# Group averages ahead of the terms, GpSimd work in halves, and a quantizer's last periods moved to VectorE

## The edit

In the quantizer's five last periods everything that GpSimd and ScalarE did for the one-hots, and GpSimd's settling of the residuals and its products, is issued by VectorE; the final subtractions from X are interleaved with them; TensorE waits on a new semaphore there. In stage four the group averages are issued ahead of TensorE's terms of an item pair, the first pair of them at i = 2 and 4 (they stood behind those of i = 2 and 3) and the second at i = 5 and 6. GpSimd's row differences, second differences and additions of an output are each made in two halves, the differences at items 3 and 9, the additions at items 6 and 12 of the following even pass (they stood behind item 19 of the odd pass).

```diff
--- before.py
+++ after.py
@@ -48,6 +48,7 @@
 FAR = ("pool", "act", "act", "act")
 KEPT = 4
 DRAIN = 5
+LATE_HOTS = (G - 2 + G, G - 2 + G + 2 * G)
 LOWEST = -3.0e38
 
 
@@ -149,6 +150,7 @@
         s_side = sem("side")
         s_sign = sem("sign")
         s_signed = sem("signed")
+        s_last = sem("last_onehots")
         s_out = sem("out")
         s_later = sem("later_weights")
         s_alone = sem("alone")
@@ -290,7 +292,11 @@
                     if k == 0 and mid:
 
                         v, vi, vp = mid
-                        pe.wait_ge(s_near, START + v * G + G)
+                        if scoring or w == ALL:
+                            pe.wait_ge(s_near, START + v * G + G)
+                        else:
+                            pe.wait_ge(s_near, START + (ALL - 2) * G + 2)
+                            pe.wait_ge(s_last, START + LATE_HOTS[v - (ALL - 2)])
                         if vi == 0:
                             pe.wait_ge(s_pick_slot[vp], START + (16 if use is None else (use + (1 - vp)) * 16))
                         if not isinstance(v, int) or v > 0:
@@ -301,8 +307,9 @@
                         pick(vi, vp, 0, 0)
                     if k == 1 and mid:
                         v, vi, vp = mid
-                        for e in FARS:
-                            pe.wait_ge(s_far[e], START + v * len(FARS[e]) + len(FARS[e]))
+                        if scoring or w == ALL:
+                            for e in FARS:
+                                pe.wait_ge(s_far[e], START + v * len(FARS[e]) + len(FARS[e]))
                         pick(vi, vp, 0, 1).then_inc(s_steps, 1)
                     if k >= 2 and early:
                         v, vi, vp = early
@@ -396,7 +403,7 @@
                             act.wait_ge(s_res, START + v + UNITS)
                         nc.scalar.activation(signed[:], ps[:, PICK, :], ACT.Sign,
                                              bias=const["minus_tiny"][:]).then_inc(s_sign, 1)
-                    if fresh:
+                    if fresh and scoring:
                         v, vi, vp = fresh
                         if k % 2:
                             far(v, vi, k // 2)
@@ -481,7 +488,7 @@
                 if early:
                     near(early[0], early[1], 1)
 
-            periods(pool, period, DRAIN)
+            periods(pool, period, 0)
 
         @block.vector
         def _(dve):
@@ -583,11 +590,57 @@
                     if isinstance(w, int) and w < 2:
                         late_quarters(w, k)
 
-            periods(dve, period, DRAIN)
-            for i in range(UNITS):
+            def hot(v, i, g, c):
+
+                dve.wait_ge(s_ib, START + v * G + (g + 1))
+                nc.vector.tensor_scalar(onehot[:, i % 2, g, c, :], ib16[:, i % 2, g, :], iota[:, c:c + 1], None,
+                                        ALU.is_equal).then_inc(s_last, 1)
+
+            def settle(v, i):
+
+                dve.wait_ge(s_sign, START + v + 1)
+                nc.vector.tensor_tensor(signed[:], signed[:], step[:, i % KEPT, :], ALU.mult).then_inc(s_signed, 1)
+                dve.wait_ge(s_signed, START + v + 1)
+                nc.vector.tensor_tensor(res[:, i, :], res[:, i, :], signed[:], ALU.subtract).then_inc(s_res, 1)
+
+            def leave(i):
+
                 dve.wait_ge(s_res, START + ALL + i + 1)
                 xi = X[:, i * HALF:(i + 1) * HALF]
                 nc.vector.tensor_tensor(xi, xi, res[:, i, :], ALU.subtract).then_inc(s_out, 1)
+
+            def drain(w, i, scoring, par, use):
+                if scoring:
+                    return period(w, i, scoring, par, use)
+                early, fresh, mid, done = (back(w, i, par, n) for n in (1, 2, 3, 5))
+                if early:
+                    dve.wait_ge(s_top, START + early[0] * TILES + TILES)
+                    dve.sem_inc(s_alone, 1)
+                    find(early[1], SLOTS - 1)
+                if fresh:
+                    v, vi, vp = fresh
+                    for g in range(2 if early else 0, G):
+                        hot(v, vi, g, 0)
+                    for g in range(G):
+                        hot(v, vi, g, 1)
+                if done:
+                    settle(done[0], done[1])
+                if i == 0:
+                    for e in range(UNITS - DRAIN):
+                        leave(e)
+                if mid:
+                    v, vi, vp = mid
+                    dve.wait_ge(s_middle, START + v + 1)
+                    nc.vector.tensor_tensor(res[:, vi, :], res[:, vi, :], ps[:, PICK, :],
+                                            ALU.add).then_inc(s_off, 1)
+                    dve.wait_ge(s_off, START + v + 1)
+                    dve.wait_ge(s_product, START + v)
+                    nc.vector.tensor_tensor(product[:, vi % 2, :], res[:, vi, :], step[:, vi % KEPT, :],
+                                            ALU.mult).then_inc(s_product, 1)
+                if done:
+                    leave(done[1])
+
+            periods(dve, drain, DRAIN)
             dve.wait_ge(s_out, START + UNITS)
 
 
@@ -1190,6 +1243,7 @@
 SNAKE = 9
 MID = SNAKE // 2
 EPITCH = W + 2 * MID
+CUT = EPITCH // 2
 OFFC = SNAKE + 1
 POINTS = [k for d in range(1, MID + 1) for k in (MID - d, MID + d)]
 ITEMS = [(3, 0), (5, 0), (2, 0), (6, 0), (2, 1), (1, 0), (6, 1), (7, 0), (1, 1), (1, 2), (0, 0), (7, 1), (7, 2), (8, 0),
@@ -1310,7 +1364,7 @@
             for j in range(J):
                 columns(j)
             for j in range(J):
-                sp.wait_ge(s_out, START + j + 1)
+                sp.wait_ge(s_out, START + 2 * (j + 1))
                 for g in range(G):
                     sp.dma_start(out[J * g + j].rearrange("c h w -> c (h w)"),
                                  X[C * g:C * g + C, HW * j:HW * (j + 1)]).then_inc(s_store, 16)
@@ -1408,6 +1462,12 @@
                     if i == 0 and p == 0:
                         for c in range(CUMS, 2 * CUMS):
                             running_sum(p, c)
+                    if h == 1 and j + 1 < J and i in (2, 4):
+                        group_average(0, j + 1, i // 2 - 1)
+                    if h == 1 and j and i in (5, 6):
+                        if i == 5 and j + 1 < J:
+                            pe.wait_ge(s_gstd[0], START + j + 2)
+                        group_average(1, j - 1, i - 5)
                     terms(p, i)
                     if i == 0 and h == 0 and j:
                         pe.wait_ge(s_edge, START + 4 * (j + 1))
@@ -1434,14 +1494,6 @@
                     else:
                         if i < 5:
                             own_rows(p, i)
-                        if j + 1 < J and i in (2, 3):
-                            group_average(0, j + 1, i - 2)
-                        if j and i == 5:
-                            if j + 1 < J:
-                                pe.wait_ge(s_gstd[0], START + j + 2)
-                            group_average(1, j - 1, 0)
-                        if j and i == 6:
-                            group_average(1, j - 1, 1)
                         if i == 7:
                             if j:
                                 pe.wait_ge(s_gstd[1], START + j)
@@ -1505,7 +1557,7 @@
             def output(j):
                 act.wait_ge(s_gs[1], START + j * GS + GS)
                 if j:
-                    act.wait_ge(s_out, START + j)
+                    act.wait_ge(s_out, START + 2 * j)
                 nc.scalar.activation(y[:], raw[:, 1, :], ACT.Relu, bias=gstat[:, 1, 5:6],
                                      scale=gstat[:, 1, 4:5]).then_inc(s_y, 1)
 
@@ -1583,21 +1635,31 @@
                         pool.wait_ge(s_edge, START + j * 4 + 2)
                     nc.gpsimd.tensor_copy(dst, src).then_inc(s_edge, 1)
 
-            def slope(j):
+            def slope(j, half):
                 pool.wait_ge(s_edge, START + j * 4 + 4)
-                nc.gpsimd.tensor_tensor(down[:, j % 2], xe[:, j, 1:, :], xe[:, j, :-1, :],
+                at = slice(0, CUT + 1) if half == 0 else slice(CUT + 1, EPITCH - 1)
+                nc.gpsimd.tensor_tensor(down[:, j % 2, at], xe[:, j, at.start + 1:at.stop + 1, :], xe[:, j, at, :],
                                         ALU.subtract).then_inc(s_down, 1)
 
-            def bow(j):
-                pool.wait_ge(s_down, START + j + 1)
-                nc.gpsimd.tensor_tensor(bend[:, j % 2], down[:, j % 2, 1:, :], down[:, j % 2, :-1, :],
-                                        ALU.subtract).then_inc(s_bend, 1)
+            def bow(j, half):
+                pool.wait_ge(s_down, START + j * 2 + half + 1)
+                at = slice(0, CUT) if half == 0 else slice(CUT, EPITCH - 2)
+                nc.gpsimd.tensor_tensor(bend[:, j % 2, at], down[:, j % 2, at.start + 1:at.stop + 1, :],
+                                        down[:, j % 2, at, :], ALU.subtract).then_inc(s_bend, 1)
+
+            def add_output(j, half):
+                pool.wait_ge(s_y, START + j + 1)
```

(37 more changed lines are left out.)

## The program it belongs to

```python
x = x + _L0_conv_ref(_gn(x), codebooks)     # residual vector quantizer
x = x + _L1_conv_ref(_gn(x), ...)           # convolutions and an FFT product in 8x8 patches
x = x + _L2_conv_ref(_gn(x), ...)           # row and column scans of a 9-tap convolution
x = x + _L3_conv_ref(_gn(x), ...)           # snake convolution

# the quantizer: eight stages one after the other
d = jnp.sum(res * res, axis=1, keepdims=True) - 2.0 * jnp.einsum('ne,ke->nk', res, cb) + jnp.sum(cb * cb, axis=1)
idx = jnp.argmin(d, axis=1)
res, q = res - cb[idx], cb[idx]

# the snake convolution
off = jnp.tanh(group_norm(conv2d(x, w_off, b_off, (1, 1), 'SAME'), g_gn_off, b_gn_off, K))
y_off = off[:, :K]
upper = jnp.cumsum(y_off[:, CENTER + 1:], axis=1)
lower = jnp.flip(jnp.cumsum(jnp.flip(y_off[:, :CENTER], axis=1), axis=1), axis=1)
... # sample x bilinearly at those row offsets, columns shifted by -4 to 4
out = conv2d(deformed, w_dsc, b_dsc, (K, 1), 'VALID')
return jax.nn.relu(group_norm(out, g_gn, b_gn, w_dsc.shape[0] // 4))
```

## Where the time went without the edit

| what | before |
|---|---|
| median of three executions | 1644.4 us |
| profiled execution, its own time | 1646.22 us |
| profiled execution, span of the trace | 1643.3 us |
| TensorE (PE) matmul busy | 1389.7 us (85%) |
| VectorE (DVE) busy | 1240.0 us (75%) |
| GpSimd (POOL) busy | 1076.4 us (66%) |
| ScalarE (ACT) busy | 977.5 us (59%) |

### One profiled run, no edit

One profiled execution on the slowest core, in us unless ns is written; L12 is line 12 of the kernel. 1 busy time (PEld: TensorE's weight loads), 2 busy tenths in 40 slices (PEclk: granted clock), 3 DMA queues, 4 the chain that ended last, 5 costly groups with the idle time before them and its releaser, 6 DMA issues. The chain is left out here.

```text
span 1643.3 us, 36454 instructions
## 1 busy us (share of the span) xinstructions
PE 1389.7 (85%) x11793; PEld 605.9 (37%) x11812; DVE 1240.0 (75%) x4975; ACT 977.5 (59%) x1652; POOL 1076.4 (66%) x783
## 2 busy tenths in 40 slices
PE   3999999999999999999982999985888738676675
PEld 1333333333333333333331777753656401111111
DVE  4899999999999899999975354444222357877786
ACT  2488888888888788888881444321000025656554
POOL 4579999989999899999994223232000049788786
PEclk9999999999999999999996999997999958897877
DMA  7000000000000000000002435501000031010000
GB/s 166 8 2 9 5 9 4 2 11 5 9 4 2 11 5 9 4 2 2 1 2 57 98 83 115 115 0 53 1 2 2 1 87 44 1 44 14 1 14 26
DMA packets 18468, 42.27 MB, mean 26 GB/s; under 512 B 6501, under 2 KB 8137, under 8 KB 18269
## 3 DMA queue, kind: packets, MB, share of 16 engines
q1 hardware_dynamic: 16540, 38.50, 10.4%
q10 hardware_dynamic: 1728, 1.35, 0.4%
HBM read 8.92 MB, written 2.10 MB: 7 GB/s over the span
## 5 line engine op out<-in xcount | busy, mean ns | idle before, releaser
L444 POOL TENSOR_SCALAR l_onehot<-l_ib,c_iota 128x512 bf16<-128x512 f16 x256 | 400.6, 1565 | 58.3 <-ACT l_ib L391 58.3
L553 DVE FIND_INDEX8 l_idx<-l_top,l_scored 128x8 uint32<-128x256 f32 x1024 | 419.7, 436 | 0.0
L254 PE MATMUL ps<-l_ct_slot,l_res 32*128 32x512 f32 x2048 | 411.6, 613 | 0.0
L570 DVE CUSTOM_DVE_ANT_0 l_scored<-ps,l_gain 128x256 f32<-128x256 f32 x1024 | 383.8, 432 | 18.4 <-ACT l_gain L373 17.5
L373 ACT ACTIVATE l_gain<-ps 128x768 f32<-128x768 f32 (+1 forms) x384 | 284.2, 740 | 117.2 <-PE ps L254 116.6
L1609 POOL TENSOR_TENSOR l_isum<-l_term 128x512 f32<-128x512 f32 x160 | 205.1, 1313 | 65.9 <-DVE l_term L1711 34.5
L277 PE MATMUL ps<-l_onehot,l_cbp_slot 128*32 128x512 bf16 x3072 | 214.6, 386 | 6.6 <-POOL l_onehot L444 3.3
L248 PE MATMUL ps<-l_csq,l_row_slot 32*128 32x512 bf16 x1024 | 155.3, 397 | 17.9 <-DVE l_csq L548 6.4
L1362 PE MATMUL ps<-l_isum,w_l_w_dsc 64*64 64x512 f32 x640 | 104.8, 723 | 69.8 <-POOL l_isum L1609 68.9
L254 PEld LDWEIGHTS ps<-l_ct_slot,l_res 32*128 32x128 f32 x2048 | 155.9, 194 | 11.7 <-issue 0.9
L1537 ACT ACTIVATE ps<-ps,w_l_minus 128x512 f32<-128x512 f32 x192 | 118.3, 663 | 67.3 <-DVE l_term L1711 50.2
(11 more groups left out here) (157 smaller groups left out, 1955.5 us busy)
## 6 DMA issues: line engine op xcount, KB each, us to landing
l_xi<-l_xt SPq DMA_DIRECT2D x48, 384.0 KB, 7.0
l_xi<-l_xz SPq DMA_DIRECT2D x48, 144.2 KB, 3.1
X<-in_x SPq DMA_DIRECT2D x16, 128.0 KB, 7.9
out<-X SPq DMA_DIRECT2D x16, 128.0 KB, 2.1
l_ct<-in_codes_t SPq DMA_DIRECT2D x4, 448.0 KB, 13.0
l_ct_slot<-l_ct SPq DMA_DIRECT2D x7, 256.0 KB, 2.3
l_cbp_slot<-l_cbp SPq DMA_DIRECT2D x8, 96.0 KB, 1.9
l_wt<-in_l_w SPq DMA_DIRECT2D x1, 768.0 KB, 3.9
```

Of the source, the lines that this page charges most:

```text
L254: pe.matmul(ps[:, at + n - FIRST[k], :], res[rows, i, P * tt:P * (tt + 1)], ct_slot[rows, par, :], start=False, stop=True, skip_group_chec ...
L444: nc.gpsimd.tensor_scalar(onehot[:, i % 2, g, 0, :], ib16[:, i % 2, g, :], iota[:, 0:1], None, ALU.is_equal).then_inc(s_near, 1)
L553: nc.vector.max_index(idx8[:, i % 2, n, :], top[:, i % 2, n:n + 1].to_broadcast([P, 8]), scored[:, WIDE * (k % 3) + n - FIRST[k], :]).then ...
L570: nc.vector.tensor_tensor_reduce(out=scored[:, WIDE * (k % 3) + m, :], in0=ps[:, WIDE * (k % 2) + m, :PAIRED], in1=gain[:, WIDE * (k % 2) ...
```

## A guess before measuring

The prediction took waits for late sums and a group average to bound stage four's odd passes, and GpSimd the quantizer's end. Savings of 15 us and 7 us sum to 22 us, giving 1622.5 us, range 1611 to 1635.

## Measured

Faster: a run takes 1.5% less time than it did.

The changed kernel takes 1619.55 us, the median of four executions (1617.46 to 1622.22), against 1644.48 us before. The ratio is 0.9853 with a 95% interval of 0.9835 to 0.9871: 1.5% faster, about 24 us by the ratio and 24.9 by the medians. The profiled execution took 1617.46 us, with a span of 1614.5 us.

What follows compares the result with a forecast made beforehand.

Steps and rivals of the forecast that it cites:

- The first average: Odd passes of stage four: VectorE's 3.88 us wait for the group average, queued behind late terms and rows, mostly goes.
- The halved differences: Odd passes of stage four: halving GpSimd's 3.43 us bend block removes most of VectorE's 1.78 us wait for a late sum.
- 15 us for stage four: Three odd passes with a following image: most of 5.7 us idle each goes, counted as 5 us each, 15 in all.
- ScalarE's ramps: Later half of an odd pass in stage four: the ramps limit it and stay, so 5 us is counted.
- 41.5 us for pass 3: Stage four before the change: the time pass 3, one of the odd passes, was said to take.
- The total: Whole kernel: 22 us saved, giving 1622.5 us.
- The moved additions: Stage four: output addition moves from two odd passes to two even ones, costs its 2.35 us as before, no net change.
- The quantizer's end: Quantizer's last periods: GpSimd set the end, VectorE's last operations ending at 882.44 us; VectorE's takeover saves 7 us.
- 0.4 us for a half-precision one-hot: Quantizer's last periods on VectorE: the prediction's own estimate per one-hot, ending the work near 874.
- count of 38 operations: VectorE in the quantizer's last periods: 14 one-hots, ten settling operations, eight subtractions, three additions, three products; near 878 at 0.69 us.
- The way to the other side: VectorE's waits pass 882 us, stage four's moves stop TensorE or GpSimd later: 1650 us; slower by over 0.2% had 0.04.

## Afterwards

### Why the prediction was right

**Main cause.** The kernel became 24 us faster for two reasons. Two edits put an end to a chain of waits in the odd passes of stage four: passes 1, 3 and 5 together are 21.5 us shorter in the traces than with the averages and the differences put back. And VectorE ends the quantizer about 6 us earlier. The chain was: GpSimd works on the next image's second differences for 3.43 us; its sums come late; TensorE idles 3.9 us for them, after which its granted clock reads 0.53 over the next stretch (0.50, that is 1.2 of 2.4 GHz, in all but its ends); the terms and image rows then take 3.64 us; only behind them stands the matmul that averages the next image's means over its group; VectorE waits 3.88 us for that and writes no terms meanwhile; ScalarE idles 7.5 us for want of terms. TensorE's part of it in pass 3 before, then ScalarE's:

```profile
1463.43 1.93 PE L1362 MATMUL ps<-l_isum,w_l_w_dsc 64*64 64x512 f32 x8 [3.86 <-POOL l_isum L1609]
1465.13 1.94 PE L1362 MATMUL ps<-l_xe,w_l_w_dsc 64*64 64x512 f32 x8
1467.00 0.38 PE L1324 MATMUL ps<-l_mv,w_l_avg 128*128 128x1 f32 x2
1469.58 0.38 PE L1354 MATMUL ps<-l_parts,l_ones 128*128 128x512 bf16 x1 [2.19 <-ACT ps L1537]
1469.88 1.57 PE L1362 MATMUL ps<-l_isum,w_l_w_dsc 64*64 64x512 f32 x8
1471.20 1.95 PE L1362 MATMUL ps<-l_xe,w_l_w_dsc 64*64 64x512 f32 x8
...
1468.77 1.92 ACT L1537 ACTIVATE ps<-ps,w_l_minus 128x512 f32<-128x512 f32 x3 [7.52 <-DVE l_term L1711]
```

Cut at the moment when VectorE reads the first average, pass 3 takes (us, one trace each):

| kernel | up to the first average | from there to the next pass | clock behind that moment |
|---|---|---|---|
| before | 14.85 | 28.95, of which 2.35 the output addition | falls |
| averages and differences put back | 14.82 | 26.57 | falls |
| the same, TensorE kept busy while it waits | 13.19 | 25.16 | stays at 1.00 |
| the same without that, the first average ahead | 10.88 | 26.51 | low at first |
| all averages ahead, differences whole | 10.87 | 26.51 | low at first |
| averages behind, differences halved | 11.65 | 26.74 | falls |
| changed kernel | 9.37 | 25.13 | stays at 1.00 |
| changed kernel, quantizer's old end | 9.37 | 26.44 | low at first |

"Falls" means that the granted clock read 1.00 at the cut and 0.50 later, "low at first" that it read 0.50 there or right behind it.

**The first average was the right one to name.** The prediction said that VectorE's wait for one group average, queued on TensorE behind late terms, was what the move would remove. With the averages and the differences both put back, passes 1, 3 and 5 took 39.8, 41.4 and 41.2 us; with this one average alone ahead of the terms 35.7, 37.4 and 37.3 us, 12.0 us less in all; with all four ahead the same to 0.02 us. Moving the three others brought nothing, as far as this was run, with the differences whole.

**The halved differences were right as a mechanism.** They were expected to take most of the 1.78 us for which VectorE waited for the late sum. That wait measured 0.26 us, and with the averages ahead the stretch up to the first average fell from 10.87 to 9.37 us: 1.5 us. They can do more than that. With the averages behind the terms, halves alone shortened the three passes by 10.4 us (39.76 to 34.75, 41.39 to 38.39, 41.23 to 38.88), and on top of the averages by 9.4 us, that is 3 us a pass. The table tells where the rest lies: in pass 3 the stretch behind the first average is 1.4 us shorter where the clock stayed at 1.00, and not shorter where it fell all the same (26.44 us against 26.51).

**The step that was sized too small: 15 us for stage four, which measured 21.5 us in the traces.** The prediction added the two idle times of VectorE in one pass, 5.7 us, and took 5, since ScalarE's ramps were said to limit the later half of a pass. Its 41.5 us for pass 3 leave out the output addition; with it the pass took 43.80. Up to the first average the three passes shortened by 5.7, 5.5 and 5.4 us against the kernel with both put back: the 5.7 us came nearly whole. Behind it they shortened by another 2.1, 1.4 and 1.3 us, which the prediction had given up. In pass 3 this lies where TensorE's clock had fallen again at i = 3, the next pair of items (0.50 for 3 us, image rows in 1.95 us instead of 1.06), so that the second average came late, ScalarE waited 1.72 us for it and VectorE 1.08 us for ScalarE. In the changed kernel's trace the second average follows the first result by 4.35 us instead of 5.67, and the 1.72 us are 0.22. With the quantizer's old end and the same stage four the clock did fall, and the second average followed by 5.66 us. So in passes 3 and 5 this last part hangs on the clock, and an execution may have it or not. Behind that, ScalarE's ramps do limit the pass: VectorE's last waits for ramps in pass 3 (0.47, 1.42 and 0.97 us) are the same before and after. That part was right, only it began later in the pass than was said.

**The total came out nearer than its largest term.** The prediction was 22 us, the medians give 24.9, though stage four exceeded its 15 us by 6.5 in the traces. By the medians averages and halves together are worth less than by the traces: with both put back the kernel took 1638.24 us, 18.7 us more than the changed one (17.4 by the ratios to before). The closeness is in part the luck of which executions were profiled.

**The clock was left out.** The prediction took TensorE's terms and rows to be late because of the sums alone, and did not look at the clock they ran at. With both edits undone and fourteen unread matmuls put into TensorE's idle time, the sums were as late as before, the clock stayed at 1.00, the wait for the average fell from 3.85 to 2.21 us, and passes 1, 3 and 5 shortened by 8.6 us together. So about 2.9 us a pass of the old chain were the fallen clock and what followed from it, in pass 3 1.6 us ahead of the first average and 1.4 behind it. The page of the Trainium skill "TensorE: Matmul & The Clock Gate", section "What's actually happening", says that the throttled state is the default and activity releases it. The trace agrees with its direction, 1.00 with the engine kept busy against 0.53 after 3.8 us of idle. After the change TensorE idles 1.90 us at this place and went on at 1.00 in one trace and at 0.57 in the other. What decides between the two was not found.

**The moved additions are neutral, as predicted.** With averages and differences undone and only the additions moved, the eight passes take 275.6 us against 275.4. What left passes 3 and 5 (2.4 and 2.8 us) came back in passes 4, 6 and 7 (2.8, 1.4 and 1.3 us).

**The quantizer's end was sized about right: 7 us, measured 6.2.** The block's end came 7.2 us earlier, of which 1.0 was there before the last periods began; with the quantizer's old code put back, the next block began 6.5 us later, although its last search had ended 1.0 us earlier. Over all traces the stretch between the two is 27.1 to 29.4 us with the new end and 33.4 or 34.6 with the old, so the 6.2 stand for anything from 4.0 to 7.5. The estimate of 0.4 us for a half-precision one-hot, for which the prediction named no row, was near: fourteen took 346 ns each, those on GpSimd 1.57 us. With it the prediction's count of 38 operations would have ended the work near 874, with 0.69 us for all of them near 878; it took a value between. The work was not the only limit: VectorE idled 1.06 and 2.39 us for TensorE's picks and twice 0.67 us for ScalarE's sign, waits that the count left out and the choice of the value between happened to cover. The page "VectorE: DVE Perf Modes" of the Trainium skill, section "The perf-mode tier table", gives a two-tensor operation in fp32 the slowest mode and a tensor-scalar operation in bf16 a faster one. The trace agrees in direction for the one-hots, fp16 in and bf16 out, 346 ns for 512 elements against 686 for the two-tensor operation; the factor here is 2.0, where the page's figures for 2048 elements (693 and 2293 ns) give 3.3.

**The way to the other side did not come about.** It was that VectorE's in-order waits stretch the last periods past 882 us and the moved averages and split blocks stop TensorE or GpSimd later, 1650 us. The last subtraction ended at 875.2 us, and the longest wait for the data of an average in its new place in pass 3 was 0.8 us, in front of terms that waited another 1.05 us for their sum.

### What to carry to other kernels

When an engine waits for a tiny operation of another (here a one-column matmul), look at what stands ahead of it in that engine's program order, and issue it as soon as its own input is there. One such matmul was worth 4 us in each of three passes (with the differences whole); the others that were moved for company were worth nothing. Before adding up idle times, look at the granted clock behind TensorE's idle times: a shorter wait in front can save more than itself. And look at a second trace of the same code before you explain a difference of 1 or 2 us: here two traces of the same stage four differed by 2.5 us over the eight passes.

### What the runs showed of the hardware

In the kernel before, TensorE's granted clock read 1.00 during the 3.83 us of idle and 0.53 in the work behind it: the cost of an idle time stands in the next stretch, not in its own. The same eight matmuls of terms took 1.93 us there and 1.09 us after the 1.90 us idle time of the changed kernel.

The length of the idle time alone did not decide. After 1.90 us the clock stayed at 1.00 in the changed kernel's trace and fell in that of the kernel with the same stage four and the quantizer's old end (terms in 1.61 us, image rows in 1.95). After 2.19 us it fell in the kernel before and stayed in the one with fourteen extra matmuls ahead. These matmuls, 512 columns in bf16, filled 3.19 us of an idle time of 3.7 us; the clock behind them read 1.00, and the passes were shorter with them than without.
